# Sixteen-head attention in a two-layer tower: the matmuls of the row maximum cut into groups of 32 columns, and the loop over heads written out

**Profile.** The page is one execution under the profiler, slowest core; times in us unless marked ns, Lnnn a source line. Parts: engine busy times, 40 slices in busy tenths (PEclk is TensorE's granted clock), DMA queues, the critical chain, the costliest instruction groups (busy, mean ns, idle before and its releaser), DMA issues. The chain is left out here.

```text
span 4627.6 us, 105338 instructions
## 1 busy us (share of the span) xinstructions
PE 4137.6 (89%) x34736; PEld 1910.2 (41%) x34736; DVE 3265.1 (71%) x3951; ACT 2665.9 (58%) x5088; POOL 420.4 (9%) x785
## 2 busy tenths in 40 slices
PE   7589999999999967999999265999999999997798
PEld 5223333333333255777777232333333333233565
DVE  6699889889889545212221357989889889892998
ACT  3258888888888811333333021888878888785111
POOL 3000000000000001111111410000000000000000
PEclk9789999999999966999999676999999999998999
DMA  3311111111111022444444232111111111111000
GB/s 103 111 28 40 34 37 41 37 33 41 39 33 39 13 80 102 162 159 154 153 157 159 62 100 75 30 44 40 36 41 42 36 39 43 38 26 52 7 14 16
DMA packets 171907, 288.89 MB, mean 62 GB/s; under 512 B 74451, under 2 KB 127526, under 8 KB 166438
## 3 DMA queue, kind: packets, MB, share of 16 engines
q1 hardware_dynamic: 156950, 156.47, 11.6%
q0 software_dynamic: 14480, 126.16, 7.7%
HBM read 228.49 MB, written 53.22 MB: 61 GB/s over the span
## 5 line engine op out<-in xcount | busy, mean ns | idle before, releaser
L454 DVE TENSOR_REDUCE Bc_tile_max<-Bc_ps_max 128x1 f32<-128x1024 f32 x1024 | 1204.0, 1219 | 166.2 <-PE Bc_ps_max L368 142.0
L454 DVE TENSOR_REDUCE Ac_tile_max<-Ac_ps_max 128x1 f32<-128x1024 f32 x1024 | 1204.0, 1219 | 156.5 <-PE Ac_ps_max L368 132.3
L432 ACT ACTIVATE Bc_probs<-Bc_ps_s 128x512 f32<-128x512 f32 x2048 | 1110.3, 596 | 310.0 <-PE Bc_ps_s L385 262.1
L432 ACT ACTIVATE Ac_probs<-Ac_ps_s 128x512 f32<-128x512 f32 x2048 | 1110.3, 596 | 301.4 <-PE Ac_ps_s L385 252.9
L385 PE MATMUL Ac_ps_s<-Ac_q_rows,Ac_k_rows 99*32 99x512 bf16 x8192 | 634.2, 386 | 6.5 <-ACT Ac_probs L432 6.5
L385 PE MATMUL Bc_ps_s<-Bc_q_rows,Bc_k_rows 105*32 105x512 bf16 x8192 | 634.1, 385 | 6.5 <-ACT Bc_probs L432 6.5
L1546 DVE SCALAR_TENSOR_TENSOR Me_prod<-Me_ps_h,Me_wts,Me_gated 128x256 f32<-128x256 f32 (+1 forms) x273 | 131.7, 483 | 620.4 <-ACT Me_gated L1518 602.7
L396 PE MATMUL Bc_ps_o<-Bc_probs,Bc_v_ones 128*32 128x512 f32 x4096 | 539.9, 602 | 17.9 <-ACT Bc_probs L432 7.7
L396 PE MATMUL Ac_ps_o<-Ac_probs,Ac_v_ones 128*32 128x512 f32 x4096 | 538.4, 601 | 9.1 <-ACT Ac_out_t L438 6.2
L1486 PE MATMUL Me_ps_h<-Me_rows_t,Me_wts 128*128 128x256 f32 (+1 forms) x2184 | 492.8, 383 | 7.6 <-DMA Me_wts<-in_experts,Me_which 7.6
L366 PE MATMUL Ac_ps_max<-Ac_k_rows,Ac_q_rows 48*128 48x512 bf16 x1024 | 410.2, 445 | 70.2 <-DMA Ac_low_half<-A_parts_k 27.0
(11 more groups left out here) (290 smaller groups left out, 3300.2 us busy)
## 6 DMA issues: line engine op xcount, KB each, us to landing
M_slot_out<-Me_outs SPq DMA_DIRECT2D x39, 256.0 KB
Ac_q_rows<-A_parts_q SPq DMA_DIRECT2D x128, 64.0 KB
Ac_k_rows<-A_parts_k SPq DMA_DIRECT2D x64, 128.0 KB
Ac_spread<-A_inv SPq DMA_DIRECT2D x128, 64.0 KB, 1.9
Bc_q_rows<-B_parts_q SPq DMA_DIRECT2D x128, 64.0 KB
Bc_k_rows<-B_parts_k SPq DMA_DIRECT2D x64, 128.0 KB
Bc_spread<-B_inv SPq DMA_DIRECT2D x128, 64.0 KB, 2.0
A_parts_q<-Ap_partsq SPq DMA_DIRECT2D x24, 256.0 KB, 2.4
```

The costliest lines, as they stand in the source:

```text
L432: nc.scalar.activation(probs[n % PROBS][:], ps_s[bank_turn(h, n) % 3][:], ACT.Exp, scale=scale).then_inc(exp_done, 1)
L454: nc.vector.tensor_reduce(tile_max[:, h.slot % 2, n // QB, n % QB // MW:n % QB // MW + 1], ps_max[p % 2][:].rearrange("p a n -> p (a n)"), ...
```

**Starting point.**

| | before |
|---|---|
| median of 3 runs | 4628.41 us (4627.96 to 4632.34) |
| the profiled execution's own time | 4629.36 us |
| its span in the trace | 4627.6 us |
| TensorE matmul busy | 4137.6 us (89%), 34736 instructions |
| TensorE weight load busy | 1910.2 us (41%) |
| VectorE busy | 3265.1 us (71%) |
| ScalarE busy | 2665.9 us (58%) |
| L454, both layers | 2 x 1204.0 us |
| L432, both layers | 2 x 1110.3 us |
| granted TensorE clock, mean | 0.934 |

**Reference program.**

```python
scores = jnp.einsum('bihd,bjhd->bhij', q, k) * SCALE      # second layer: + slope * (j - i)
attn = jax.nn.softmax(scores, axis=-1)
out = jnp.einsum('bhij,bjhd->bihd', attn, v).reshape(B, S, D)
```

**Patch.** All engines now go through the 32 heads without a loop. Each matmul of `two_for_max`, which produced 128 columns of the array (128 queries) from 512 keys, becomes four matmuls of 32 columns; a pair becomes eight, which alternate between the lower and the upper half of the rows. The operands, the banks, the order of the pairs among the scores and the semaphores stay.

```diff
-        LOOPS = (heads - 4) // 4
-        assert LOOPS * 4 == heads - 4
-
         def every_head(eng, step):
 
-            step(Head(0, 0), 3)
-            with eng.Fori(0, LOOPS) as i:
-                for u in range(1, 5):
-                    step(Head(i, u), 3)
-            for c in range(heads - 3, heads):
-                step(Head(0, c), heads - 1 - c)
+            for c in range(heads):
+                step(Head(0, c), min(3, heads - 1 - c))
...
-                nc.tensor.matmul(banks[0], q[0:KX_ALL, t:SEQ:KT], k[0:KX_ALL, 2 * m * 512:(2 * m + 1) * 512],
-                                 start=True, stop=True)
-                nc.tensor.matmul(banks[1], low[64:64 + KX_ALL, t:SEQ:KT],
-                                 low[64:64 + KX_ALL, SEQ + m * 512:SEQ + (m + 1) * 512], start=True, stop=True
-                                 ).then_inc(max_scored, 1)
+                for c in range(0, 128, 32):
+                    of_q = slice(c * KT + t, (c + 32) * KT, KT)
+                    nc.tensor.matmul(banks[0][c:c + 32, :], q[0:KX_ALL, of_q], k[0:KX_ALL, 2 * m * 512:(2 * m + 1) * 512],
+                                     start=True, stop=True)
+                    mm = nc.tensor.matmul(banks[1][c:c + 32, :], low[64:64 + KX_ALL, of_q],
+                                          low[64:64 + KX_ALL, SEQ + m * 512:SEQ + (m + 1) * 512], start=True, stop=True)
+                mm.then_inc(max_scored, 1)
```

**Estimate beforehand.** VectorE's 39.0 us of reductions were taken to bound a head of 41.27 us. 4628 - 72 (loop) - 70 (half the possible gain, 1.1 us x 64 heads) = 4486 us, 8 times in 10 between 4415 and 4580 us.

**After the run.** Change in run time: -1.0%.

| | before | after |
|---|---|---|
| median | 4628.18 us (4 runs) | 4580.49 us (4578.04 to 4582.65, 4 runs) |
| span of the profiled execution | 4627.6 us | 4577.4 us |
| ratio, 95% interval | | 0.9895 [0.9878, 0.9912] |

What follows compares the result with a forecast made beforehand.

Steps and rivals of the forecast that it cites:

- The first term: In the loop over heads of both attention cores: writing out the seven turns of each layer saves about 72 us.
- the second: On TensorE, from cutting the maximum pairs into 32 columns: 1.1 us a head x 64 heads = 70 us gained.
- The loop: The head holding the jump back takes 5.2 us more than 41.27 us; 14 x 5.2 = about 72 us saved.
- The borders between the maxima and the scores: On TensorE: 0.21 us a step lost as the array empties between 128-column and 32-column work; freed, 3.4 us a head.
- this doubt: On TensorE: half-row and full-row tiles may still not overlap; with the ring, a reason to take half, 1.1 us a head.
- the ring of waits: TensorE, VectorE and ScalarE wait for each other; VectorE's 39.0 us of reductions allow at most 2.2 of 41.27 us.
- the poor end: Only the loop's part remains, about 4556 us, or a smaller gain if the larger number of matmuls costs some.
- The slower side: A pair's eight matmuls run as two sets, 0.23 us more a pair: 256 us added, 72 saved, about 4812 us; slower 0.11.

**Why the prediction was right in its direction and wrong in its size.**

**What decided the outcome.** The kernel became 48 us faster (ratio 0.9895 [0.9878, 0.9912]) because the 12 jumps back of the loop over heads (six in each of two layers) are gone. The heads written out with the maximum pairs left whole took 4555.7 us, 71 us less than the kernel before. The cut of the maxima's matmul pairs into eight matmuls of 32 columns, the other half of the change, costs: it takes 25 of the 71 us back. The forecast was a gain of 142 us, 72 from the loop and 70 from the cut. The first term held; the second was the failure, a loss of 25 us in place of a gain of 70.

**The loop: right, 72 us forecast, 71 us measured, the closeness by luck.** The forecast took the 5.2 us by which the head with the jump was longer (46.44 and 41.27 us) times 14 turns. In the trace there are 12 stops, of 5.0 us in the first layer and 6.2 us in the second, 67 us together; the heads between them became about 0.1 us shorter with the loop gone, for a reason that no run shows, some 5 us more. So the sum held while its parts were off and cancelled: the count was two too high, the one head that was read holds 0.5 us that stays after the change, and the second layer's stops are longer. Two costs make up a stop. TensorE stood for 2.9 to 4.0 us with no engine to wait for, and soon after its granted clock was 0.50 (1.2 and not 2.4 GHz) for 5 to 7 us, in which a maximum matmul took 0.64 us and not 0.43 us. With TensorE's loop alone written out the kernel took 4574.9 us, and between 300 and 1500 us and between 2900 and 4100 us its clock was 1.00: 52 of the 71 us are TensorE's. Of the other 19 us 12 are seen at the same twelve places, 1.0 us each, and at one of them ScalarE, at the turn of its own loop, took up finished scores 1.4 us after they were done; 7 us are not located.

In the kernel before a 16 KB packet of an instruction queue starts inside each of TensorE's twelve idle stretches and ends about 1.5 us before the next matmul; with TensorE's loop written out that queue's packets start more than 9 us apart in the attention cores. The Trainium skill, "Runtime: NRT & Kernel Launch", Instruction fetch mechanics, says in substance that a taken branch whose target lies outside the instruction memory's present pages makes the sequencer fetch that page before it goes on; the packets agree with that, though no run separated the fetch from the rest of the jump.

**The borders between the maxima and the scores: this step failed.** In each of a head's 16 steps TensorE goes from scores to maxima and back to scores, and at these two borders the sets of matmuls start further apart than the 0.23 us between two sets of scores, by 0.21 us together. The prediction read this as the array emptying between work of 128 and of 32 columns, and held that 32 columns on both sides would free it. They freed nothing. After the change the distances were 0.31 and 0.39 us, with 0.30 and 0.37 us before. What both kernels have in common is that the maxima use tiles of half the array's rows (48 and 54 rows) and the scores tiles of all of them (99 and 105 rows). Two kernels that compute half of the maxima in the same four matmuls of 32 columns, and differ in the height alone, took 4477.6 us with full height and 4561.9 us with half height. With full height the scores started 0.23 us after the last maximum, as two sets of scores do, and with half height 0.36 us. So a difference in the number of rows alone is enough to hold the sets apart. Whether a difference in columns alone would do it too was not run. The Trainium skill, "TensorEngine Tiling (Array Packing)", Key Properties, says that a change of the tiling mode drains the engine; the two runs agree for a change of the rows. The prediction named this doubt ("half-row tiles and full-row tiles may still not overlap") and then paid it with half of the gain, where it took all.

**How much room the ring of waits leaves: right in size, had the borders gone.** TensorE, VectorE and ScalarE wait for each other in a ring. The prediction held that 39.0 us of reductions on VectorE bound a head from below and took half of the 2.2 us above it, 1.1 us. With maxima in tiles of full height a head took 39.94 us, against 41.27 us with half height, 1.3 us less. That pair of runs leaves half of the maxima out, so it shows what tiles of one height are worth (a part of it may come from the maxima's own sets, which start 0.27 us apart with half height) and is no way to get it: in full height a pair needs two such sets, one after the other. Whether both sets in full height would still gain was not run.

**What the cut costs: not in the sum.** It was named as a loss at the poor end and given no number. A head takes 41.59 us with eight matmuls in a pair and 41.17 us with whole pairs, 0.42 us more, and 60 heads of that are the 25 us. With the four of one half alone, the rest left out, it took 41.27 us, so that most of the 0.42 us comes with the second four. What was seen of it: the next scores start 0.39 us after a pair in place of 0.37 us, the eight start one after another within 0.02 to 0.03 us, and weight loads in groups win nothing, 135 ns for 32 columns and 141 ns for 128. The theory that the number of matmuls alone sets the cost fell: with four of 64 columns in a pair the kernel took 4610.6 us, slower than with eight, and one load took 193 ns. The Trainium skill, "TensorE: Matmul & The Clock Gate", Weight-path perf modes, says that the fast weight load is used only for the full 128 columns with a type other than fp32; the load of 64 columns, longer than that of 128, agrees. What share of the 0.42 us the loads have and what share the eight starts was not measured.

**The slower side.** That the eight would run as two sets, one after the other, at about 4812 us, did not come about: all eight start within 0.02 to 0.03 us of each other.

**What to carry to other kernels.**

A jump back in a loop with a long body can stop an engine: here TensorE stood for 3 to 4 us at each and ran at half clock for some us more. Read what the turn takes against what its parts take, and write out every engine's loop, since the next engine's jump showed here once the first was gone. Before work is cut to make neighbours overlap, ask which properties of the two tile forms differ, rows as well as columns: here the rows alone held them apart, and matching the columns bought nothing. Cutting the columns made the weight loads longer (64 columns, 193 ns) or hardly shorter (32 columns, 135 ns, against 141 ns for 128), so that a cut has to pay by more than these cost.

**What the runs showed of the hardware that I had not expected.**

- Loads of bf16 weights: 128 columns 141 ns, 64 columns 193 ns, 32 columns 135 ns, each in groups that load side by side.
- Sets in tiles of half height and sets in tiles of full height start 0.30 to 0.43 us apart, with maxima of 128, 64 or 32 columns; sets of full height and 32 columns start 0.23 us apart, and two of half height and 32 columns 0.27 us.
- A stop of 3.97 us was followed by about 5 us at a granted clock of 0.50; with TensorE's loop alone written out, where the stops left are shorter, it stayed at 1.00.
- A 16 KB packet of an instruction queue starts inside each of the twelve stretches in which TensorE stands at a jump back.
- Twelve thousand matmuls more, each with its load, cost 25 us in all: eight start within 0.02 to 0.03 us.
